# Transposed projection of q and k, two chunks at a time, in a linear-attention and FFN kernel

## Chip, cores, metric

One Trainium2 chip, one core of it. The metric is device time in microseconds (us) of one launch, the median over runs.

## What is computed

One sequence of 1,024 tokens, model width 256, f32. Attention is linear and causal, 16 query heads over 4 key and value heads of width 128, followed by a gated FFN with ternary weights; both have a residual and a layernorm behind them.

```
q = x @ Wq.T ; k = x @ Wk.T ; v = x @ Wv.T          # 16, 4 and 4 heads of 128
q = q*cos + rotate_half(q)*sin ; k the same         # rotary, rotate_half = [-x[64:], x[:64]]
qf = elu(q) + 1 ; kf = elu(k) + 1                   # = min(exp(.), 1) + relu(.)
state += kf (outer) v ; z += kf                     # running over the tokens
out = (qf . state) / (qf . z + 1e-6)
x = layernorm(x + out @ Wo.T)
w1q, w3q, w2q = ternary(w1, w3, w2)                 # scale = mean |w|, hidden 682
x = layernorm(x + (silu(x @ w1q.T) * (x @ w3q.T)) @ w2q.T)
```

## The kernel before

Every product that feeds a sum of f32 accuracy is done in fp32r as three matmuls, low x high, high x high and high x low. The high part is a ScalarE copy to fp32r, the low part a subtraction on VectorE or GpSimd. Attention itself (scores times values, q times state, k times values) is plain f32.

The 1,024 tokens are eight chunks of 128. A unit is k, v or one of four groups of four q heads: 512 columns. `project(c, u)` keeps the chunk of x stationary (128 tokens wide) and moves 512 columns of weight: six matmuls a unit, and the result has the tokens on the partitions. `rotate` (L867, L871) multiplies it on VectorE by the cosines and, with halves exchanged, by the sines; `add_rotation` (L1234) adds both on GpSimd; `turn_q` (L425) then turns each q head by a TensorE transpose, since `scores` wants q and k transposed. ScalarE takes exp and relu from PSUM (L674, L675), VectorE joins them (`make_qf`, L890), `q_high` on ScalarE and `q_low` on GpSimd (L1238) split the result. k is rotated and made a feature in natural form, used so for the state, and turned by `turn_k` (L434) for the scores.

A slot is one chunk and one group; 32 slots, chunk after chunk, groups inside. Each engine has its own instruction stream whose order is written out by hand, and waits on semaphores that count steps. TensorE's slot is the following; the projections in it are those of the next chunk.

```
turn_q(c, g + 1) if g < GROUPS - 1 else turn_q(c + LOOP, 0)
scores(c, g, par)
turn_attn(*before(c, g))
for u in IN_SLOT[g]:          # [["k", 0], ["v", 1], [2], [3]]
    project(c + LOOP, u)
if g == 2:
    turn_k(c + LOOP, 1 - par)
attend(c, g, par)
out_project(*before(c, g))
```

`attend` (L461, L464, L467) is eight f32 matmuls of 129 columns and one that updates the state. `turn_attn` (L477) and `out_project` (L490) handle the slot before. VectorE's slot is mask of the scores (L897), low split of the turned attention (L919), feature of the next q, rotations of the next chunk, and normalise (L904 to L914). Chunks 1 to 6 are in a hardware loop of three rounds, chunk 0 and chunk 7 are written out. The first chunk's projections are made in f32 from the raw weights (L411), before those are split.

All DMAs are issued by SyncE: x transposed, weights piece by piece (512 KB each) into seven places that are used again, and the FFN weights (L353 to L358) once the places are free. ScalarE sums |w1| and |w2|, VectorE |w3|, in the last slot of chunk 0, and TensorE adds them over the partitions (L586) ahead of chunk 1. The ternary weights are made by a comparison on GpSimd and another on VectorE (L993) in chunk 7.

The FFN works on two halves of 512 tokens: `hidden` (L516) makes h1 and h3 of one of six hidden blocks (114 or 112 wide) with eight matmuls of 512 columns, then tanh (L747), silu (L1014), gate (L1023), high and low split, and `down` (L533) adds the block into four tiles. The first half begins in chunk 7. `residual2`, the statistics, power on GpSimd and the normalisation end the kernel.

## Time and profile before

| what | value |
|---|---|
| three runs | 299.9, 299.16, 296.6 us, median 299.16 |
| the profiled execution, first to last instruction | 295.7 us |
| TensorE busy | 272.6 us, 92% |
| VectorE busy | 229.7 us, 78% |
| ScalarE busy | 126.8 us, 43% |
| GpSimd busy | 146.3 us, 49% |
| mean granted TensorE clock | 0.985 |
| read from HBM, written | 10.35 MB, 1.05 MB |

For the profiled execution the page gives only its span from first to last instruction, 295.7 us, and no time of its own; it stands 0.9 us below the lowest run and 3.5 us below the median. Busy time of TensorE is modelled with overlapping matmuls, so the distance between starts says what a matmul costs.

### The profile page before, as it was taken

What the parts mean: (1) busy time and instruction counts of PE and PEld (TensorE: products, weight loads), DVE (VectorE), ACT (ScalarE), POOL (GpSimd) and SP (SyncE); (2) the same over time, 40 slices, a digit from 0 to 9 for tenths busy, and PEclk for the clock granted to TensorE, in tenths of its full rate; (3) what the DMA queues carried; (4) which work ended last, traced back from release to release, by engine and by line L of the source; (5) the groups of instructions that cost most, each with busy time, mean ns of one, the idle gap of its engine ahead of it and who ended that gap; (6) DMA issues with size and microseconds to landing.
All of it is one profiled execution on the core that took longest, in us unless ns stands there. A gap on an engine that the chain in (4) does not pass through costs nothing. (4 is left out here: it accounts for less than half of the span.)

```text
span 295.7 us, 5394 instructions
## 1 busy us (share of the span) xinstructions
PE 272.6 (92%) x1800; PEld 237.7 (80%) x1800; DVE 229.7 (78%) x456; ACT 126.8 (43%) x223; POOL 146.3 (49%) x114
## 2 busy tenths in 40 slices
PE   5999885999999999999999999999999889999970
PEld 4456675889998999999999999999998769797760
DVE  1899987787778778867886787778778896975784
ACT  3655765153335342544244424433543434233434
POOL 0698888934444435533553355335437386143322
PEclk9999999899999999999999999999999999999996
DMA  7994071000000000000000000000000000000004
GB/s 226 389 359 147 0 248 39 0 0 4 0 2 0 2 0 0 0 0 0 0 0 0 0 0 0 0 0 0 0 0 0 2 1 0 3 0 0 2 0 143
DMA packets 8031, 11.59 MB, mean 39 GB/s; under 512 B 422, under 2 KB 5584, under 8 KB 8016
## 3 DMA queue, kind: packets, MB, share of 16 engines
q1 hardware_dynamic: 8016, 11.40, 11.5%
q8 instruction: 8, 0.13, 0.2%
q14 instruction: 7, 0.06, 0.1%
HBM read 10.35 MB, written 1.05 MB: 39 GB/s over the span
## 5 line engine op out<-in xcount | busy, mean ns | idle before, releaser
L1238 POOL TENSOR_TENSOR q_lo<-qf,q_hi 128x512 fp32r<-128x512 f32 x32 | 41.4, 1295 | 95.3 <-ACT q_hi L655 95.3
L674 ACT ACTIVATE q_exp<-ps 128x512 f32<-128x512 f32 x32 | 19.1, 597 | 71.5 <-PE ps L425 70.8
L461 PE MATMUL ps<-v,probs 128*128 128x129 f32 x256 | 47.7, 276 | 1.8 <-DVE probs L897 1.8
L1234 POOL TENSOR_TENSOR q_rot<-rope_cos,rope_sin 128x512 f32<-128x512 f32 x32 | 45.8, 1432 | 0.5 <-DVE rope_sin L871 0.2
L464 PE MATMUL ps<-state,qf 128*128 128x129 f32 x224 | 43.3, 275 | 0.0
L461 PEld LDWEIGHTS ps<-v,probs 128*128 128x128 f32 x256 | 39.0, 191 | 3.7 <-DVE probs L897 2.3
L655 ACT ACTIVATE q_hi<-qf 128x512 fp32r<-128x512 f32 x32 | 20.2, 632 | 49.9 <-DVE qf L890 49.9
L490 PE MATMUL ps<-wo_hi,at_lo 128*128 128x256 f32 x128 | 38.4, 300 | 1.8 <-DVE wo_lo L850 1.1
L394 PE MATMUL ps<-w_hi,xc_lo 128*128 128x512 f32 x84 | 36.0, 429 | 0.1
L897 DVE TENSOR_TENSOR probs<-ps,const 128x512 f32<-128x512 f32 x32 | 22.1, 690 | 18.0 <-PE ps L447 18.0
L490 PE MATMUL ps<-wo_lo,at_hi 128*128 128x256 f32 x128 | 35.7, 279 | 0.0
L490 PE MATMUL ps<-wo_hi,at_hi 128*128 128x256 f32 x128 | 35.6, 278 | 0.0
L464 PEld LDWEIGHTS ps<-state,qf 128*128 128x128 f32 x224 | 34.0, 192 | 0.0
L394 PE MATMUL ps<-w_hi,xc_hi 128*128 128x512 f32 x84 | 33.8, 402 | 0.0
L394 PE MATMUL ps<-w_lo,xc_hi 128*128 128x512 f32 x84 | 33.5, 399 | 0.0
L867 DVE TENSOR_TENSOR rope_cos<-ps,const 128x512 f32<-128x512 f32 x40 | 27.4, 684 | 4.4 <-PE ps L394 3.6
L919 DVE TENSOR_TENSOR at_lo<-ps,at_hi 128x512 fp32r<-128x512 f32 x32 | 22.0, 688 | 10.1 <-ACT at_hi L655 10.1
L871 DVE TENSOR_TENSOR rope_sin<-ps,const 128x512 f32<-128x512 f32 x40 | 27.2, 679 | 0.0
L890 DVE SCALAR_TENSOR_TENSOR qf<-q_exp,q_relu 128x512 f32<-128x512 f32 x32 | 26.9, 840 | 0.2 <-ACT q_relu L675 0.2
L490 PEld LDWEIGHTS ps<-wo_hi,at_lo 128*128 128x128 f32 x128 | 24.2, 189 | 2.4 <-DVE wo_lo L850 1.3
L490 PEld LDWEIGHTS ps<-wo_hi,at_hi 128*128 128x128 f32 x128 | 24.2, 189 | 0.0
L490 PEld LDWEIGHTS ps<-wo_lo,at_hi 128*128 128x128 f32 x128 | 24.1, 188 | 0.0
(120 smaller groups left out, 596.5 us busy)
## 6 DMA issues: line engine op xcount, KB each, us to landing
raw_ffn<-wq_t SPq DMA_DIRECT2D x3, 512.0 KB, 7.6
raw<-wo_t SPq DMA_DIRECT2D x3, 512.0 KB, 9.1
raw_ffn<-w_t SPq DMA_DIRECT2D x2, 682.0 KB, 4.9
x_all<-x_seq SPq DMA_DIRECT2D x1, 1024.0 KB, 9.9
out<-x_all SPq DMA_DIRECT2D x8, 128.0 KB, 1.8
xt_all<-x_t SPq DMA_DIRECT2D x1, 896.0 KB, 10.1
const<-tables SPq DMA_DIRECT2D x1, 672.0 KB, 11.3
raw_ffn<-w_t SPq DMA_DIRECT2D x1, 570.0 KB
```

The source lines that it names most:

```text
L394: last = nc.tensor.matmul(bank(u), xp[:, k, :], wp[:, k, :], start=(k == 0 and n == 0), stop=(k == KT - 1 and n == 2))
L461: last = nc.tensor.matmul(o, probs[:, h * P:(h + 1) * P], v1[par][:, g, 0:VW], start=True, stop=no_state)
L464: last = nc.tensor.matmul(o, qf[g % 2][:, h * P:(h + 1) * P], state[:, g, 0:VW], start=False, stop=True)
L490: last = nc.tensor.matmul(y_ps, ap[:, h * P:(h + 1) * P], wp[:, hh, :], start=(hh == 0 and n == 0), stop=(hh == HEADS - 1 and n == 2))
L655: return nc.scalar.activation(out_ap, in_ap, ACT.Copy)
L867: nc.vector.tensor_tensor(rc[b][:, :].rearrange("p (a e) -> p a e", e=HALF), src, cos.unsqueeze(1).to_broadcast([P, 2 * REP, HALF]), ALU.mult)
L871: last = nc.vector.tensor_tensor(rs[b][:, :].rearrange(halves, t=2, e=HALF), bank(u).rearrange(halves, t=2, e=HALF)[:, :, ::-1, :], sin.to ...
L890: ends(nc.vector.scalar_tensor_tensor(qf[g % 2][:, :], q_exp[:, :], 1.0, q_relu[:, :], ALU.min, ALU.add), v_qf)
L897: ends(nc.vector.tensor_tensor(probs[:, :].rearrange(hq, h=REP), score_ps.rearrange(hq, h=REP), causal.unsqueeze(1).to_broadcast([P, REP, P]),
L919: ends(nc.vector.tensor_tensor(at_lo[:, :], at_ps, at_hi[:, :].bitcast(F32), ALU.subtract), v_al)
L1234: ends(nc.gpsimd.tensor_tensor(dst[:, :], rc[b][:, :], rs[b][:, :], ALU.add), st)
L1238: ends(nc.gpsimd.tensor_tensor(q_lo[:, :], qf[g % 2][:, :], q_hi[:, :].bitcast(F32), ALU.subtract), g_ql)
```

## The change

q and k are projected already transposed, for a pair of chunks (256 tokens). The weight is now the stationary operand, 128 columns at a time, and 256 columns of transposed x move past it: 24 matmuls a unit and pair. The weights' rows are reordered on the host (`by_halves`) so that a block of 128 rows holds the first halves, or the second halves, of two heads. The rotation is then: VectorE multiplies the whole unit (1,024 columns) by cosines and, with the blocks exchanged, by sines; two half steps on GpSimd subtract and add; and four DMAs from on-chip memory to on-chip memory (`turn_unit`, issued by SyncE) put the halves of each head together. `turn_q` is gone. k's natural form is now what has to be made: `turn_k` turns it and ScalarE copies it. exp and relu read the turned unit from on-chip memory and write in place.

The slots run pair, group, chunk of the pair. Projections of the next pair are spread over the eight slots; v is projected by chunk. q_hi and q_lo have two buffers. In a slot TensorE does scores, projection, output of two slots back, turns of x1 and k, attend, and the attention turn of one slot back. Layernorm 1 works on two chunks at a time.

The FFN works on four blocks of 256 tokens, 24 steps of `hidden` with eight matmuls of 256 columns; the first block is in the slots 26 to 31. Both comparisons of w1 and w3 are on VectorE, in slot 23. The loops are all written out. `dynamic_dma_scratch_size` is 1024.

```diff
-            def turn_q(c, g, first=False):
-                for h in range(REP):
-                    last = nc.tensor.transpose(turn_ps[:, h * P:(h + 1) * P],
-                                               q_rot[g][:, h * HD:(h + 1) * HD], ident)
...
+            def turn_unit(u):
+                sp.wait_ge(r_add, 2 * (u + 1))
+                if u == 2:
+                    sp.wait_ge(v_qf, 1)
+                elif u in (3, 4):
+                    sp.wait_ge(v_qf, u - 1)
+                elif u > 4:
+                    sp.wait_ge(v_qf, u)
+                dst = turned(u).rearrange("p (r h) t -> p r h t", h=2)
+                for half in range(2):
+                    for h in range(2):
+                        sp.dma_start(dst[half * HALF:(half + 1) * HALF, :, h, :],
+                                     rot[h * HALF:(h + 1) * HALF, half, :, :]).then_inc(s_turn[u % 2], 16)
...
+            turn_unit(0)
+            load_piece(6)
+            turn_unit(1)
+            load_xt(1)
+            load_cs(1)
+            for i in (7, 8, 9):
+                wait_split(sp, [Q1, Q2, Q3][i - 7])
+                load_piece(i)
+            turn_unit(2)
+            turn_unit(3)
+            turn_unit(4)
+            sp.wait_ge(v_qf, 4)
+            sp.dma_start(x_all[:, :, :], x_seq.rearrange("(c p) d -> p c d", p=P)).then_inc(s_x, 16)
+            for i in (6, 7, 8, 9):
+                wait_split(sp, i)
...
+            for pair in range(PAIRS):
+                if pair:
+                    turn_unit(unit(pair, 3))
+                    turn_unit(unit(pair, 4))
+                if pair + 2 < PAIRS:
+                    sp.wait_ge(v_x, pair + 1)
+                    sp.wait_ge(a_x, pair + 1)
+                    load_xt(pair + 2)
+                    sp.wait_ge(v_rot, unit(pair, 4) + 1)
+                    load_cs(pair + 2)
+                if pair + 1 < PAIRS:
+                    for r in range(3):
+                        turn_unit(unit(pair + 1, r))
...
+            def project(u, a):
+                pair, r = divmod(u, UNITS)
+                if a == 0:
+                    pe.wait_ge(a_x, pair + 1)
+                    pe.wait_ge(v_x, pair + 1)
+                    pe.wait_ge(v_rot, u - 1 if u < UNITS - 1 else u)
+                for t in range(2):
+                    at = (2 * a + t) * P
+                    for k in range(KT):
+                        for m, (wp, xp) in enumerate([(hi, xl), (hi, xh), (lo, xh)]):
+                            last = nc.tensor.matmul(dst[:, a, t, :], wp[:, k, at:at + P], xp[:, k, :],
+                                                    start=(k == 0 and m == 0), stop=(k == KT - 1 and m == 2))
...
+                if j == 0:
+                    if pair:
+                        project(unit(pair, 3), 1)
+                    project_v(2 * pair + 1)
+                elif j == 1:
+                    project(unit(pair, 4), 0)
+                    project(unit(pair, 4), 1)
+                elif j == 2 and more:
+                    project_v(2 * pair + 2)
+                    if pair:
+                        project(nxt, 0)
+                elif j == 3 and more:
+                    if pair == 0:
+                        project(nxt, 0)
+                    project(nxt, 1)
+                elif j == 4 and more:
+                    project(nxt + 1, 0)
+                    project(nxt + 1, 1)
+                elif j in (5, 6) and more:
+                    project(nxt + 2, j - 5)
+                elif j == 7 and more:
+                    project(nxt + 3, 0)
...
+            def exp_relu(u):
+                act.wait_ge(s_turn[u % 2], 64 * (u // 2 + 1))
...
+                nc.scalar.activation(dst[:, :, :], turned(u), ACT.Exp)
+                nc.scalar.activation(turned(u), turned(u), ACT.Relu).then_inc(a_ex, 1)
...
+                if n >= 2:
+                    split_attn(n - 2)
+                if j == 0:
+                    if pair:
+                        exp_relu(unit(pair, 2))
+                    copy_v(2 * pair + 1)
+                if n == 1:
+                    exp_relu(2)
+                if j == 2:
+                    exp_relu(unit(pair, 3))
+                    if more:
+                        copy_v(2 * pair + 2)
+                if j == 4:
+                    exp_relu(unit(pair, 4))
+                if j == 5 and more:
+                    exp_relu(nxt)
+                if j == 6 and more:
+                    exp_relu(nxt + 1)
+                    k_high(pair + 1)
+                if n == 0:
+                    split_x(1)
+                    split_weight(K)
+                    split_weight(Q0)
+                if n in (1, 2, 3):
+                    split_weight(n + 6)
+                if n == 6:
+                    sum_weights()
+                if n + 1 < SLOTS:
+                    q_high(n + 1)
...
+            def rotate(u):
+                dve.wait_ge(p_u, u + 1)
+                if u:
+                    dve.wait_ge(r_add, 2 * u)
...
+                if j == 4 and more:
+                    add_unit(nxt)
+                if j == 5 and more:
+                    add_unit(nxt + 1)
+                if j == 7 and more:
+                    add_unit(nxt + 2)
+                if n + 1 < SLOTS:
+                    q_low(n + 1)
+                if n in (0, 1, 2):
+                    add_unit(n + 2)
```

The diff shows in turn SyncE's `turn_unit` and its order (where the FFN weights are left out between two parts), TensorE's `project` and the part of its slot in which `j` is the slot's place in the pair and `nxt` the next pair's first unit, ScalarE's `exp_relu` and slot, VectorE's `rotate`, and GpSimd's slot. VectorE's slot 4 of the first pair is normalise, low split, mask, the feature of q's fourth group, the rotation of the next pair's second unit and `split_weight(9)`.

Semaphores in it: `r_add` counts half adds, `v_rot` rotated units, `v_qf` features, `s_turn` landed turns by parity of the unit, `a_kn` ScalarE's copies of natural k.

## Rows read from the trace of the kernel before

**Rows 1.** The page, first part: busy time of each engine, share, instructions.
```profile
PE 272.6 (92%) x1800; PEld 237.7 (80%) x1800; DVE 229.7 (78%) x456; ACT 126.8 (43%) x223; POOL 146.3 (49%) x114
```

**Rows 2.** Busy us of each engine in two stretches, then clock, DMA.
```profile
20.00:50.10 30.10, 24.28 (x153) 20.27 (x152) 28.03 (x46) 18.19 (x31) 25.80 (x15) 1.00 0.41 131
50.10:79.10 29.00, 29.00 (x192) 26.26 (x193) 21.93 (x49) 11.86 (x22) 14.31 (x11) 0.94 0.01 2
```

**Rows 3.** Timeline of TensorE, 90 to 122 us: start, length, what.
```profile
90.54 0.39 PE L394 MATMUL ps<-w_lo,xc_hi 128*128 128x512 f32 x1
...
92.64 0.40 PE L394 MATMUL ps<-w_lo,xc_hi 128*128 128x512 f32 x1
92.87 0.38 PE L505 MATMUL ps<-const,raw 128*128 128x128 f32 x2
...
95.34 0.28 PE L490 MATMUL ps<-wo_lo,at_hi 128*128 128x256 f32 x1
...
96.37 0.28 PE L490 MATMUL ps<-wo_lo,at_hi 128*128 128x256 f32 x1
96.50 0.60 PE L425 MATMUL ps<-const,q_rot 128*128 128x128 f32 x4
96.85 0.48 PE L447 MATMUL ps<-q_hi,kt_lo 128*128 128x512 f32 x1
97.17 0.40 PE L447 MATMUL ps<-q_hi,kt_hi 128*128 128x512 f32 x1
...
106.27 0.38 PE L461 MATMUL ps<-v,probs 128*128 128x129 f32 x2
...
108.20 0.37 PE L490 MATMUL ps<-wo_hi,at_lo 128*128 128x256 f32 x1
...
121.82 0.38 PE L505 MATMUL ps<-const,raw 128*128 128x128 f32 x2
```

**Rows 4.** Timeline of the start, weight loads of the first chunk.
```profile
8.54 0.19 PEld L411 LDWEIGHTS ps<-raw,xt_all 128*128 128x128 f32 x1 [0.24 <-issue]
...
8.97 0.19 PEld L411 LDWEIGHTS ps<-raw,xt_all 128*128 128x128 f32 x1 [0.24 <-issue]
```

**Rows 5.** Groups by line and form: busy us, mean ns, idle before.
```profile
L1234 POOL TENSOR_TENSOR q_rot<-rope_cos,rope_sin 128x512 f32<-128x512 f32 x32 | 45.8, 1432 | 0.5 <-DVE rope_sin L871 0.2
L1238 POOL TENSOR_TENSOR q_lo<-qf,q_hi 128x512 fp32r<-128x512 f32 x32 | 41.4, 1295 | 95.3 <-ACT q_hi L655 95.3
...
L850 DVE TENSOR_TENSOR w_lo<-raw_ffn,w_hi 128x1024 fp32r<-128x1024 f32 x2 | 3.4, 1718 | 0.0
...
L655 ACT ACTIVATE wo_hi<-raw 128x1024 fp32r<-128x1024 f32 x3 | 3.0, 1047 | 0.0
L1222 POOL TENSOR_TENSOR w_lo<-raw,w_hi 128x1024 fp32r<-128x1024 f32 x1 | 2.8, 2818 | 0.0
L850 DVE TENSOR_TENSOR w_lo<-raw,w_hi 128x1024 fp32r<-128x1024 f32 x2 | 2.4, 1220 | 2.7 <-ACT w_hi L655 2.7
```

**Rows 6.** Timeline of SyncE, issues of the FFN weights.
```profile
36.45 0.37 SPq L353 DMA_DIRECT2D raw_ffn<-w_t  x1
...
37.84 2.56 SPq L358 DMA_DIRECT2D raw_ffn<-w_t  x1
```

**Rows 7.** DMA issues: count, KB each, median us from issue to landing.
```profile
out<-x_all SPq DMA_DIRECT2D x8, 128.0 KB, 1.8
```

**Rows 8.** Timeline, 32 to 62 us, ScalarE's wait for the last weights.
```profile
47.48 1.27 ACT L735 ACTIVATE x1t_hi<-raw_ffn 114x1280 fp32r<-114x1280 f32 x1 [1.60 <-DMA raw_ffn<-w_t]
```

**Rows 9.** Timeline of TensorE, 49 to 62 us, behind a wait.
```profile
49.64 0.36 PE L586 MATMUL ps<-wsum,ones 128*128 128x4 f32 x2 [2.87 <-ACT x1t_hi L738]
...
53.05 0.63 PE L394 MATMUL ps<-w_lo,xc_hi 128*128 128x512 f32 x1
53.48 0.63 PE L394 MATMUL ps<-w_hi,xc_lo 128*128 128x512 f32 x1
```

**Rows 10.** Timeline of the end, the last matmuls.
```profile
287.02 0.74 PE L533 MATMUL ps<-w_hi,w_lo 112*128 112x256 f32 x4 [0.57 <-DVE w_lo L1005]
```

## What the change should do to the time

> **What bounds the kernel now.** I read the busy table first: TensorE is busy 92% of the span [rows 1]. Then the stretches, to see where the other 8% lies: from 20 to 50.1 us TensorE works 24.3 of 30.1 us, in the chunk after that 29.0 of 29.0, with VectorE at 21.9 [rows 2]. So from 50 us on TensorE is the bound, and ahead of 50 us the kernel pays for its start. Then TensorE's own timeline of one steady chunk [rows 3]. Busy times overlap there, so the price of a matmul is the distance between starts: a 512-column fp32r matmul 0.233 us (ten of them from 90.54 to 92.64), a 256-column one 0.1144 (95.34 to 96.37, nine steps), a group of four transposes 0.35, the first fp32r matmul behind transposes 0.32, that is 0.09 more than a later one, an attend step 1.93 (106.27 to 108.20), a chunk 28.95 (92.87 to 121.82). A 512-column f32 matmul of the first chunk is two records 0.43 apart [rows 4], 0.86 in all. From the last matmuls at 287.0 to the end of the span are 8.7 us of residual, layernorm and stores [rows 10].
>
> **TensorE's work after the change.** q turns: 32 slots x 0.35 = 11.2 us go, and nothing hides behind them now, so this is gained at the bound. Switches from f32 to fp32r: three per slot today (q turn to scores, attn turn to projection, attend to output), one afterwards (attn turn to scores): 32 x 2 x 0.09 = 5.5 us go, at most. Projections: 252 x 0.233 = 58.8 becomes 48 x 0.233 + 432 x 0.1144 = 60.6, 1.8 more. Raw products: 12 x 0.86 = 10.3 becomes 16 x 0.43 = 6.9, 3.4 less. Hidden layers: 96 x 0.233 = 22.4 becomes 192 x 0.1144 = 22.0. Attention, output and down projections are unchanged. Sum: 18 us less. A pair of chunks: 8 slots of 4.47 (scores 0.79, output 1.37, attend 1.95, turn 0.36), two V of 1.40, five units of 24 x 0.1144 = 2.75, turns of k and x1 1.2: 53.5 against 57.9.
>
> The Trainium skill ("TensorE: Matmul & The Clock Gate", Back-to-back issue gap) says that the spacing of a stream is set by weight load and matmul together, so that narrow matmuls cost more per column than wide ones; that speaks against twice the weight loads here, and by it the units would cost more than half a wide matmul each. The trace disagrees for 256 against 512 columns: 0.1144 against 0.233, a new weight in both [rows 3].
>
> **The steady pairs.** VectorE: two chunks cost 43.9 us today [rows 2]; the k low split goes to GpSimd, the wide forms save some fixed cost (1.22 for 1024 columns [rows 5]), about 41 of 53.5. GpSimd: ten half adds of 1.43, eight q splits of 1.30 and one k split of 2.8 [rows 5], 28 of 53.5. ScalarE: five pairs exp and relu of 2 x 1.05 [rows 5] and the old copies, under 30. The turn of a unit is four DMAs: issues 0.46 apart (36.45 to 37.84, three steps) [rows 6], the last lands 1.8 us after its issue, the row of a 128 KB store [rows 7]: 3.5 us from the second half add to landed. No row shows an on-chip transfer; I bound it by 2.5 and 5. In the steady slots its chain (product, two adds, turn, exp and relu, feature, q high, q low) starts one to two slots ahead, and each slot has 5.9 to 7.6 us, so it hides; the closest is the slot of the third unit, where VectorE ends 0.4 to 0.9 us late and the slot's slack is 1.1. I give it nothing there, up to 2 us a pair for the range.
>
> **The first pair is where it doesn't hide.** Here the adds are issued behind q_low(n+1) on GpSimd, exp and relu of the next unit stand ahead of q_high(n+1) on ScalarE, and the weight splits stand in between. I lay the chain out with rotate 2.4, an add pair 2.6, turn 3.5, exp and relu 2.0, feature 1.2, q_high 0.6, q_low 1.3 [rows 5].
> Start: K lands at about 6, raw product 3.45, rotate and half adds, turn(0) done at 16.5; exp, feature, k high; turn(1) waits for add_half(1,0) behind GpSimd's splits of V and Q1 (2.8 us and more each) and is done at 21.8; ScalarE copies k only after exp_relu(1), project(3) waits for that copy (a_kn 2): first scores at 27.7. Before it was 19.4.
> Slot 0: ScalarE does copy_v, split_x, K, Q0 and only then q_high(1), 33.9; q_low(1) 35.2; add(2) 37.8; turn(2) 41.3; TensorE does scores(1) at 35.3, then project(4) waits for rotate(3), which waits for add(2): 40.3.
> Slot 1: exp_relu(2) 43.3, q_high(2) 45.2, q_low(2) 46.5, scores(2); add(3) 49.1, turn(3) 52.6.
> Slot 2: exp_relu(3) 54.6, copy_v and a split, q_high(3) 56.7, scores(3) at 58.0; add(4) comes behind q_low(3): 60.6, turn(4) 64.1.
> Slots 3 and 4: TensorE runs through: scores(4) 65.3, scores(5) 71.7. add(5) is done at 66.7.
> Slot 5: SyncE is in order, and turn_unit(5) stands behind the four FFN weight loads, which wait for the low split of piece 9, VectorE's last in slot 4, at 73.4. Today the same loads are issued from 36.45 [rows 6] and the last is waited for until 47.48 [rows 8]: 11 us. Behind them come xt(2), cos_sin(2) and the turn, 1 MB at the rate of the start: landed at about 86. ScalarE waits there with exp_relu(5) ahead of q_high(6): 88.6, scores(6) 89.9 where TensorE was ready at 79.
> Slot 6: add(6) and turn(6) 92.1, exp_relu(6) 94.1, k_high 95.1, the weight sums 3.3 (2,900 columns at 1.05 per 1,024, and their read-outs), q_high(7) 99.0, scores(7) 100.3. End of the pair 106.6.
> By then TensorE has done 60 us of its 244 and stood 46; today at 50.1 it has done 35 and stood 15. So the start costs 31 us more, against 18 saved.
>
> The Trainium skill ("DMA: Bandwidth & Descriptors", Queues, rings and completion order) says that all DMAs issued by one engine go through that engine's rings and are consumed in ring order. Without it the turn would land 3.5 us after its issue at 76.1, at 79.6, and the end would come 6.4 us earlier; its issue order alone, which is the program's, costs the rest.
>
> **The rest of it.** From 106.6: 184 us of TensorE work. Later waits: ternary of w1 and w3, now with both comparisons on VectorE, in slot 23, and of w2 in slot 26, ahead of the first gates: 2.0; split_x1 behind the gates in slot 28 ahead of turn_attn: 1.7; steady 1.0; then down(12) waiting for its low gate 1.6, x1 of the last pair (residual, stats, power, two rows of x1, turn, two splits) 3.8, the last gate 2.7. Together 12.8; today some 8. End from the last matmul 8.5. Clock: after the 2.9 us wait at 49.64 TensorE ran eight matmuls at 0.43 instead of 0.233 [rows 9], at the granted level of 1.2 GHz, 1.5 us lost. Most such dips will fall in the first pair, where TensorE waits anyway; one, behind slot 6, counts: 1.5.
> Span: 106.6 + 184 + 12.8 + 8.5 + 1.5 = 313.4, against 295.7. The runs lie 0.9 to 4.2 above the traced span, the median 3.5; I add 2: **315 us**, 5% over the median of before.
>
> **Rivals.**
> A, the turns are quick and pass the loads: turns of 2.5 us save 1 in each of three serial turns, a landing at 79.6 saves 6.4, end 304 to 306. For it: nothing in the rows; it is the bound of the unseen transfer. Against: a store alone took 1.8 from issue to landing [rows 7] and four have to be issued.
> B, the other side, faster: TensorE's 18 us decide and the first pair costs no more than now. The mechanism is the slot order: project(2) and (3) are done ahead of the first scores and the chain of units would run a slot ahead. It decides if q_high(n+1) is free within some 3 us of scores(n); then 295.7 - 18 + 2 = 280 plus 3, and partly so 290. Against it stands program order on three engines: exp_relu ahead of q_high, q_low ahead of the adds, the FFN loads ahead of turn(5).
> C, VectorE becomes the bound in the steady pairs: its features now read SBUF beside a busy GpSimd; a split of 1024 columns took 1.72 beside it instead of 1.22 [rows 5]. Five features a pair at twice the price, and turns at 5 us, bring slots 3, 4 and 6 past their slack: 3 us a pair, 9 in all, end 324.
> D, weight loads exposed: each of 624 narrow matmuls at the 0.19 us of a load [rows 4] instead of 0.1144 is 47 us, end 362; the steady rows are against it [rows 3]. It is the rule of the Trainium skill ("TensorE: Matmul & The Clock Gate", Back-to-back issue gap) taken to its end.
> E, the turn isn't covered or isn't one transfer of 3.5 but of 6 or more: it adds up to 2.5 x 3 in the first pair: inside the upper range.
>
> **How the numbers follow.** Main case 0.64 (308 to 322), A 0.12, B 0.12 (of it a quarter lands within 1%), C and E 0.10, D 0.02. The range takes in A and C and leaves out B, D and the ends: 300 to 326. One per cent is what a measurement of this kernel can tell. Faster by over 1%: 0.10; within 1%: 0.08 (the slow edge of B, the fast edge of A); slower: 0.82.
>
> **What would show it.** Right: TensorE's pair period near 53.5 us in the middle; no matmul of project slower than 0.115 apart; TensorE idle before scores(2), (3), (6), (7), released by q_low and behind it by exp_relu; ScalarE waiting for a turn DMA for over 8 us around 80; the middle pairs without waits. Wrong: a first pair that ends before 90 us; pair periods above 56 us; a turn under 2.5 or over 5 us from its last add.

## The result and the profile after

The kernel after the change takes **357.98 us** (median of 4 runs, 356.69 to 359.58), the kernel before 298.19 (4 runs, 296.6 to 299.9): ratio 1.202, 95% interval 1.195 to 1.209. The forecast said 315, range 300 to 326. The direction was right, and the first pair is where most is lost, but the size wasn't right, and the middle pairs and the end lose as well: the profiled span is 357.7 us where the sum gave 313.4, 44.3 more.

The page of the kernel after: busy time of each engine, then TensorE's busy tenths and granted clock in 40 slices. Against [rows 1] TensorE's busy time is up by 7.7 us, although the transposes of q are gone, and its share fell from 92 to 78%.

```profile
PE 280.3 (78%) x2004; PEld 264.1 (74%) x2004; DVE 224.9 (63%) x397; ACT 129.4 (36%) x204; POOL 143.4 (40%) x115
...
PE   6917569399207499999879999988996989977671
...
PEclk9985859689857699999999999999997899999696
```

The slices say where to look: two bad stretches, the first third and the end, with a quiet middle. So I cut the span at the first scores matmul of each pair of chunks. Windows of after (length, busy of each engine, granted clock, DMA share, GB/s): first pair, second, third, the last pair's attention, the end.

```profile
36.00:129.50 93.50, 57.14 (x367) 53.35 (x366) 45.25 (x69) 29.48 (x42) 30.27 (x22) 0.76 0.28 72
129.50:188.70 59.20, 55.77 (x445) 53.53 (x443) 44.14 (x80) 22.73 (x33) 27.27 (x20) 1.00 0.20 50
188.70:247.40 58.70, 55.84 (x444) 53.27 (x442) 45.99 (x75) 22.70 (x33) 29.56 (x20) 1.00 0.21 49
247.40:313.50 66.10, 61.31 (x471) 59.14 (x471) 47.70 (x98) 25.89 (x48) 29.31 (x27) 0.95 0.10 25
313.50:357.70 44.20, 27.28 (x186) 24.50 (x184) 22.39 (x62) 14.27 (x32) 11.44 (x16) 0.85 0.06 18
```

The windows of before that answer to the second line (two steady chunks) and to the last (from the end of the last attend on):

```profile
79.10:137.00 57.90, 57.90 (x414) 53.02 (x414) 45.15 (x95) 23.69 (x44) 25.41 (x23) 1.00 0.00 1
...
251.90:295.70 43.80, 33.76 (x200) 27.46 (x199) 31.23 (x69) 16.21 (x28) 13.69 (x13) 0.94 0.08 25
```

The miss has three terms: the first pair ends, with the start of scores(8), at 129.5 instead of 106.6 (22.9), two middle pairs take 117.9 instead of 107.0 (10.9), and from there to the end 110.3 instead of 99.8 (10.5). A pair no longer gains anything: 59.0 us, of which TensorE stands 3.2, against 57.9 without a wait. The end takes as long as before with 6.5 us less busy time in it.

TensorE's timeline, scores(0) to scores(8), the first matmul of each (in brackets the idle time ahead of it). The forecast had 27.7, 35.3, 46.5, 58.0, 65.3, 71.7, 89.9, 100.3 and 106.6.

```profile
36.19 0.63 PE L443 MATMUL ps<-q_hi,kt_lo 128*128 128x512 f32 x1
43.85 0.71 PE L443 MATMUL ps<-q_hi,kt_lo 128*128 128x512 f32 x1 [3.88 <-issue]
56.51 0.48 PE L443 MATMUL ps<-q_hi,kt_lo 128*128 128x512 f32 x1
68.58 0.77 PE L443 MATMUL ps<-q_hi,kt_lo 128*128 128x512 f32 x1 [6.80 <-issue]
78.65 0.48 PE L443 MATMUL ps<-q_hi,kt_lo 128*128 128x512 f32 x1
85.18 0.48 PE L443 MATMUL ps<-q_hi,kt_lo 128*128 128x512 f32 x1
109.39 0.76 PE L443 MATMUL ps<-q_hi,kt_lo 128*128 128x512 f32 x1 [17.49 <-issue]
120.85 0.76 PE L443 MATMUL ps<-q_hi,kt_lo 128*128 128x512 f32 x1 [4.48 <-issue]
129.49 0.48 PE L443 MATMUL ps<-q_hi,kt_lo 128*128 128x512 f32 x1
```

The lag grows 8.5, 8.5, 10.0, 10.6, 13.4, 13.5, 19.5, 20.6, 22.9: a third at the first scores, then some at nearly each turn, and 6 at the FFN loads.

SyncE around those loads: four FFN weights, the next xt and cos_sin, then the turn of unit 5. In [rows 6] the same loads were issued from 36.45.

```profile
86.18 0.37 SPq L330 DMA_DIRECT2D raw_ffn<-w_t  x1
...
88.18 2.02 SPq L337 DMA_DIRECT2D raw_ffn<-w_t  x1
...
93.58 3.48 SPq L306 DMA_DIRECT2D turned<-rot  x4
```

The chain that ended last, in order of time, at the same place: the turn lands at 104.45, 18.3 us after SyncE came to the loads.

```profile
96.37 8.08 DMA turned<-rot
```

The same chain in a middle pair, where everything was to be hidden. It is one loop: exp and relu, feature, and then the next turn, which waits for that feature because it goes into the same tile. The scores at the end of it (slot 15) use a q that was turned long before; its high split only stands behind exp and relu of the next pair's unit in ScalarE's order.

```profile
169.01 1.05 ACT turned L675
...
170.09 1.70 DVE kft L878
...
171.85 0.59 SPq L306
...
173.79 3.35 DMA turned<-rot
...
178.12 1.04 ACT turned L675
...
180.02 0.62 ACT q_hi L648
...
182.08 0.93 PE ps L443 x3
```

From the issue at 171.85 to exp, at 177.16 in ScalarE's timeline, is 5.3 us, and TensorE stands 2.42 us ahead of 182.08. The issues are 0.64 apart, not 0.46 as in [rows 6], and the last of four lands 3.35 us later, in the median 2.4, not 1.8 as in [rows 7]. The page's DMA issues:

```profile
turned<-rot SPq DMA_DIRECT2D x72, 128.0 KB, 2.4
```

### The profile page after: what moved, and what is told of

The parts are those of the page before. It is cut to its first block, busy times and chain, and to the rows that moved or that the text cites. A ratio compares the mean times of both kernels' runs of the same rounds, so it can differ in the third digit from the quotient of the medians.

```text
span 357.7 us, 5342 instructions
## 1 busy us (share of the span) xinstructions
PE 280.3 (78%) x2004; PEld 264.1 (74%) x2004; DVE 224.9 (63%) x397; ACT 129.4 (36%) x204; POOL 143.4 (40%) x115
## 4 chain that ended last, share of the span: by engine, by line
PE 38%; DVE 15%; issue 14%; ACT 9%; DMA 7%; SPq 7%; POOL 5%; POOLq 0%; ACTq 0%; DVEq 0%
PE ps L496 8%; PE ps L387 7%; DMA turned<-rot 7%; SPq L306 5%; PE ps L524 4%; PE ps L464 4%; PE ps L462 4%; PE ps L443 4%; ACT turned L675 3%; PE ps L540 2%; PE ps L482 2%; POOL rot L1172 2%; DVE qf L878 2%; DVE by_sin L999 2%; POOL w_lo L1166 2%
## 5 line engine op out<-in xcount | busy, mean ns | idle before, releaser
L1172 POOL TENSOR_TENSOR rot<-by_cos,by_sin 128x512 f32<-128x512 f32 x37 | 49.2, 1348 | 57.0 <-DMA turned<-rot 44.6
L387 PE MATMUL ps<-xc_lo,w_hi 128*128 128x256 f32 x144 | 45.1, 314 | 5.4 <-issue 3.4
L443 PE MATMUL ps<-q_hi,kt_lo 128*128 128x512 f32 x32 | 16.5, 515 | 38.9 <-issue 38.9
L387 PE MATMUL ps<-xc_hi,w_hi 128*128 128x256 f32 x144 | 44.5, 309 | 0.0
L387 PE MATMUL ps<-xc_hi,w_lo 128*128 128x256 f32 x144 | 44.5, 309 | 0.0
L387 PEld LDWEIGHTS ps<-xc_lo,w_hi 128*128 128x128 f32 x144 | 31.6, 220 | 8.4 <-issue 5.0
L860 DVE TENSOR_TENSOR by_cos<-ps,cos_sin 128x1024 f32<-128x1024 f32 x20 | 24.4, 1221 | 14.6 <-PE ps L387 8.6
L387 PEld LDWEIGHTS ps<-xc_hi,w_hi 128*128 128x128 f32 x144 | 31.6, 220 | 1.0
L387 PEld LDWEIGHTS ps<-xc_hi,w_lo 128*128 128x128 f32 x144 | 31.5, 219 | 0.0
L524 PE MATMUL ps<-x1t_lo,w_hi 128*114 128x256 f32 (+1 forms) x96 | 27.0, 310 | 1.5 <-DVE x1t_lo L946 1.5
L524 PE MATMUL ps<-x1t_hi,w_hi 128*114 128x256 f32 (+1 forms) x96 | 26.8, 308 | 0.0
```

What stands on the lines that cost most here:

```text
L387: last = nc.tensor.matmul(dst[:, a, t, :], wp[:, k, at:at + P], xp[:, k, :], start=(k == 0 and m == 0), stop=(k == KT - 1 and m == 2))
L443: last = nc.tensor.matmul(score_ps, kp, qp, start=(m == 0), stop=(m == 2))
L524: last = nc.tensor.matmul(h_ps(i)[0:n, w, :], T[:, k, j * HW:j * HW + n], xp[:, k, at:at + PT], start=(k == 0 and m == 0), stop=(k == KT - ...
L860: nc.vector.tensor_tensor(by_cos[:, :, :, :].rearrange("p a r t -> p (a r) t"), src.rearrange("p a r t -> p (a r) t"), cos, ALU.mult)
L1172: nc.gpsimd.tensor_tensor(rot[:, a, :, :], by_cos[:, a, :, :], by_sin[:, a, :, :], ALU.add if a else ALU.subtract).then_inc(r_add, 1)
```

## The experiments

The first runs take away, one by one, what I held responsible; the spans are compared, since the stretches are read from them (after 357.7, before 295.7).

**The FFN loads.** SyncE issues them behind the first three turns of the second pair; the absolute sums move from slot 6 to slots 9 and 10.

```diff
-            for i in (6, 7, 8, 9):
-                wait_split(sp, i)
-            sp.dma_start(raw1.rearrange("p (k n) -> p k n", k=KT), ...
...
                 if pair + 1 < PAIRS:
                     for r in range(3):
                         turn_unit(unit(pair + 1, r))
+                if pair == 0:
+                    for i in (6, 7, 8, 9):
+                        wait_split(sp, i)
+                    sp.dma_start(raw1.rearrange("p (k n) -> p k n", k=KT), ...
```

> The four FFN weight loads stand behind the turns of units 5, 6 and 7 on SyncE; the sums of |w| move from slot 6 to slots 9 and 10. My theory (SyncE's order holds turn(5), and ScalarE's exp_relu(5) ahead of q_high(6) passes it on): the wait of 17.5 us ahead of scores(6) falls to 2 or 3, slot 7's by the sums' 3.3 us, and the span falls by 15 to 19 us from 357.7, to about 340. Rival (the fifth turn would be late anyway, for the adds on GpSimd): under 5 us.

335.76 us, ratio 1.128 (1.114 to 1.142); span 334.2, 23.5 less. Scores(8) starts at 107.3 instead of 129.5. The run moves two things, and the starts of the scores tell them apart: from scores(5) to scores(6) are 6.9 us instead of 24.2, 17.3 less, which is the wait behind the loads, and from scores(6) to scores(7) 8.1 instead of 11.5, the 3.3 us of the sums. Both mechanisms were right and the first somewhat dearer than expected.

**The order on ScalarE and GpSimd.** q_high(n+1) ahead of exp and relu, q_low(n+1) ahead of the half adds (except in slot 1).

```diff
+                if n != 1 and n + 1 < SLOTS:
+                    q_high(n + 1)
                 if j == 0:
                     if pair:
                         exp_relu(unit(pair, 2))
```

> q_high(n+1) and q_low(n+1) stand ahead of exp_relu and of the half adds in all slots but slot 1; FFN loads as in the changed kernel. Theory (program order makes each odd slot of the first pair wait for a turn that it doesn't need): scores(1), (3) and (7) come earlier, 8 + 6 + 4 us, and scores(6) no longer waits for turn(5), since q_high(6) needs only the feature of unit 4; but feature(5) is then waited for on VectorE ahead of mask(6), so part of the 17.5 us stays. Together 20 to 30 us, to 328 to 338. Rival (the chain of turns itself decides, order nothing): under 6 us.

349.18 us, 1.173 (1.158 to 1.188); span 347.7, 10 less: half of what was expected. TensorE's longest wait from 80 to 125 us of this run:

```profile
PE ps L496 <- DVE at_lo L919: 17.4, 3, 14.5
```

Scores(6) now starts at 84.1, but the wait for the turn behind the loads is only pushed on to the next consumer, 14.5 us ahead of the output projection. The order alone didn't bring the transfer earlier.

**Both of these edits.**

> Both edits. Theory: 30 to 38 us, to 320 to 328, since the first pair then waits only for real turns. Rival (chain of turns decides): as the late loads alone, about 340.

331.02 us, 1.112 (1.098 to 1.126); span 329.1, 28.6 less, of 33.5 if the two added up. Still 33 over before. The middle pairs take 59.2 and 59.9 us here, no less than in the kernel after, so ScalarE's order isn't what costs there: the late turn only holds another consumer. The later edits of the kernel after start from this version.

**No turns at all.** Exp and relu read rot itself; the turn DMAs are left out (so q and k stay unturned and the output isn't the reference's). The half adds still wait for the single rot tile, now until relu has read it instead of until the turn has: GpSimd stands 43.9 us for that, against 44.6 for the turns in the kernel after, and 5.6 in the next run, where the order is changed too.

```diff
-                for half in range(2):
-                    for h in range(2):
-                        sp.dma_start(dst[half * HALF:(half + 1) * HALF, :, h, :], ...
-                nc.scalar.activation(dst[:, :, :], turned(u), ACT.Exp)
+                nc.scalar.activation(dst[:, :, :], rotated, ACT.Exp)
```

> The turns by DMA are left out: exp and relu read the rotated halves where they lie, so the output isn't the reference's (heads' halves stay unexchanged between tiles); all else, order included, stays. It prices everything that hangs on the turns. Theory (turn of 5.3 us in each of some five serial steps of the first pair, FFN loads holding turn(5), 3 us a middle pair, and the low clock behind the waits): 357.7 falls by 27 + 15 + 6 + 3, to about 305. Rival (VectorE slowed beside GpSimd and the FFN in small blocks cost the most): not below 335.

329.26 us, 1.106 (1.092 to 1.121); span 328.1, 29.6 less, between the two expectations. This takes away the turns with all that stood behind them in SyncE's order, the wait behind the FFN loads too.

The same on top of the version with order and loads changed:

> Late FFN loads, q_high and q_low ahead, and the turns by DMA left out (output not the reference's): the floor of the changed kernel once turns and order are both away. Without turns alone it ran in 329.3, with order and loads alone in 331.0. If the two are the same loss counted twice (the turns cost only through the order), about 322 to 327. If they add, about 302. Either way what is left over 297.6 is none of the turns' doing: VectorE beside GpSimd at the start, matmuls dearer than I took them, the FFN in small blocks.

321.52 us, 1.080 (1.062 to 1.097); span 319.1. So the turns cost 10.0 on top of the other two, and with all three away 23.4 of the 62.0 remain. Its windows show where: first pair, two middle pairs, last pair, end.

```profile
32.30:92.90 60.60, 50.16 (x363) 47.08 (x364) 45.84 (x68) 25.91 (x35) 34.08 (x22) 0.91 0.09 29
92.90:149.80 56.90, 55.77 (x446) 53.58 (x444) 43.83 (x82) 25.84 (x39) 28.69 (x20) 1.00 0.14 46
149.80:205.70 55.90, 55.19 (x443) 53.22 (x441) 44.75 (x74) 22.13 (x32) 30.17 (x20) 1.00 0.01 1
205.70:274.90 69.20, 61.46 (x474) 59.07 (x472) 49.58 (x98) 26.40 (x49) 29.02 (x28) 0.95 0.02 5
274.90:319.10 44.20, 27.29 (x187) 24.50 (x184) 22.36 (x62) 14.28 (x32) 11.46 (x16) 0.85 0.06 19
```

The kernel before has its first scores at 19.38 and those of its third, fifth and seventh chunk at 81.10, 138.98 and 196.87. Its windows that answer to the first and the fourth line:

```profile
19.40:81.10 61.70, 55.88 (x367) 49.04 (x365) 52.24 (x100) 30.43 (x53) 42.71 (x27) 0.97 0.21 68
...
196.90:251.90 55.00, 52.23 (x371) 47.08 (x369) 43.66 (x82) 22.25 (x40) 29.66 (x22) 1.00 0.00 1
```

The first scores stand at 32.3 against 19.4 (12.9 more), the first pair itself takes 60.6 against 61.7 (1.1 less), the middle pairs 112.8 against 115.8 (3.0 less), and all behind them 113.4 against 98.8 (14.6 more, of which TensorE's busy time is 2.8). The saving exists, 1.5 us a pair, between a start ahead of the first scores and a last pair with its end that lose it many times over.

**The saving by itself.** The kernel before without its transposes of q (exp and relu read the rotated q, so the output isn't the reference's).

```diff
-                nc.scalar.activation(q_exp[:, :], turn_ps, ACT.Exp)
+                nc.scalar.activation(q_exp[:, :], q_rot[g][:, :], ACT.Exp)
```

> The kernel before without its q turns on TensorE: exp and relu read the rotated q from on-chip memory, so q goes into the scores unturned and the output isn't the reference's. It prices what the change takes away. My ledger: 32 x 0.35 for the transposes and 32 x 0.09 for one switch from f32 to fp32r behind them, 14 us, and at a steady period of 25.5 to 26 us where TensorE is the bound: 281 to 286 against 297. Rival (the chain through VectorE takes over, as it waits more the shorter the slots are): under 7 us.

288.26 us, 0.969 (0.964 to 0.974); span 286.3, 9.4 less. The same slot of two chunks in its TensorE timeline:

```profile
94.54 0.39 PE L436 MATMUL ps<-q_hi,kt_lo 128*128 128x512 f32 x1
...
121.82 0.39 PE L436 MATMUL ps<-q_hi,kt_lo 128*128 128x512 f32 x1
```

27.28 us against 28.98 before (96.85 to 125.83), 0.42 a slot, where the ledger has 0.44 (the 0.35 and one switch of 0.09). Over 32 slots that would be 13.6; only 9.4 come, between the theory and its rival; what is missing is missing at the two ends.

**Narrow matmuls.** The kernel before with each 512-column projection and hidden matmul as two of 256.

```diff
+                for w in (slice(0, GW // 2), slice(GW // 2, GW)):
...
-                            last = nc.tensor.matmul(bank(u), xp[:, k, :], wp[:, k, :], ...
+                            last = nc.tensor.matmul(bank(u)[:, w], xp[:, k, :], wp[:, k, w], ...
```

> The kernel before, with each 512-column matmul of the projections and the FFN's hidden layers made as two of 256 columns, the same work with 348 more matmuls and weight loads. By the distances in the trace of before (0.1144 against 0.233) 0 to -2 us; by the distance in the changed kernel (0.1196 in its projections) +2.2 us; by the rule that weight load and matmul set the distance together, 10 us or more slower.

298.81 us, 1.005 (1.001 to 1.009): 1.5 us. Rival D gave 362, closest of all to the measured time, by a mechanism that this run rules out for 256 columns, as does the 0.119 us of a projection matmul in the kernel after. The weight load is there to be seen, but it hides: TensorE's weight loads are busy 56.47 of 57.90 us in two chunks of it (53.02 before) and the chunks take no longer.

```profile
79.10:137.00 57.90, 57.90 (x483) 56.47 (x483) 44.56 (x95) 23.67 (x44) 25.37 (x22) 1.00 0.00 1
```

**The sums in the kernel before,** moved into chunk 1, to see whether its own wait for the FFN weights [rows 9] can be had back.

```diff
-            slot(0, 3, 0, x1=False, sum_weights=True)
-            sum_w2()
+            slot(0, 3, 0, x1=False)
+            slot(LOOP, 0, 1)
+            ...
+            sum_w1()
```

> The kernel before, with the sums of the FFN weights and the matmul that adds them moved from the end of chunk 0 to chunk 1, one more pair of chunks written out. The 2.9 us wait at 49.64, the gap before it, and the 1.5 us at the lower clock behind it go: 3 to 5 us faster, ratio 0.983 to 0.990. Rival (the waits only move to chunk 1, since ScalarE's sums hold q_high): no change.

300.25 us, 1.008 (1.004 to 1.012): 0.8% slower where 1 to 1.7% faster was expected. The theory falls. In the windows of this run the second chunk, which took the sums, has 29.2 us instead of 30.6, but the one behind it 33.2 instead of 28.9; GpSimd's comparison for the ternary w1 (3.73 us from 89.62) has moved there with them. What holds TensorE there wasn't followed further.

**GpSimd quiet at the start.** On the version with order and loads: its splits of three weight pieces wait for the first features.

```diff
-            for i in (Q2, Q3, 6):
+            pool.wait_ge(v_qf, 1)
+            split_weight(Q2)
+            pool.wait_ge(v_qf, 2)
+            pool.wait_ge(v_ql, 1)
+            for i in (Q3, 6):
```

> As order and late loads (331.0), and GpSimd makes the low parts of the pieces Q2, Q3 and 6 only after the first two features and the first q low split of VectorE. Theory (those VectorE steps took 3.2, 3.4 and 2.2 us for 1,024 columns instead of 1.2 since GpSimd runs beside them): scores(0) 3 to 5 us earlier than 35.7, though project(3) then waits for Q2's low part; the end 2 to 4 us earlier. Rival (they are slow for another reason): steps as long as before, end the same or later.

330.84 us, against 331.02: nothing. VectorE's first two features took 3.24 and 3.37 us in the kernel after; here:

```profile
23.89 1.22 DVE L881 SCALAR_TENSOR_TENSOR kft<-kft,turned 128x1024 f32<-128x1024 f32 x1 [1.27 <-ACT turned L676]
...
30.14 1.22 DVE L881 SCALAR_TENSOR_TENSOR qf<-qf,x_all 128x1024 f32<-128x1024 f32 x1 [1.51 <-ACT x_all L676]
```

```profile
28.11 1.06 ACT L675 ACTIVATE qf<-x_all 128x1024 f32<-128x1024 f32 x1 [1.91 <-DMA x_all<-rot]
```

So the slow features were the price of GpSimd working beside them. Still scores(0) came at 36.4: project(3) stands ahead of it, waits for the copies of k behind exp_relu(1), and then takes 5.3 us at the low clock. And exp of unit 1 started at 28.11 instead of 27.81. In the version compared with, it follows k_high, which waits for the slow feature; here it waits 1.9 us for the turn of unit 1. Two chains end there within 0.3 us of each other, and this edit shortened one.

**A second rot tile in the first pair,** for units 1 and 3.

```diff
+        rot_odd = x_all[:, 4:8, :].rearrange("p (a r) t -> p a r t", a=2)
-                    pool.wait_ge(s_turn[(u - 1) % 2], 64 * ((u - 1) // 2 + 1))
-                nc.gpsimd.tensor_tensor(rot[:, a, :, :], ...
+                nc.gpsimd.tensor_tensor(rot_of(u)[:, a, :, :], ...
```

> The version with both the queue and the order changed (331.0 us), where units 1 and 3 of the first pair get a rot tile of their own (in a stretch of x_all that isn't loaded yet), so that their half adds no longer wait until the turn of the unit before has left the single tile. In the kernel after, the half add of unit 1 began at 21.73, with the landing of turn 0, and turn 1 landed at 27.9. Theory (the single tile makes turns serial): that add starts at about 19.6, turn 1 and with it project(3) and scores(0) come 2 us earlier, and the whole is 2 us shorter, 329. Rival (GpSimd's weight splits or SyncE's weight loads hold turn 1 anyway): scores(0) within 0.5 us, total unchanged.

329.64 us, 1.109 (1.103 to 1.116), against 331.02 and 1.112: the intervals overlap. The half add of unit 1 did start at 19.86, but scores(0) did not come earlier (36.6):

```profile
27.37 1.06 ACT L654 ACTIVATE kt_hi<-kft 128x1024 fp32r<-128x1024 f32 x1 [2.41 <-DVE kft L884]
28.33 1.04 ACT L680 ACTIVATE qf<-x_all 128x1024 f32<-128x1024 f32 x1
```

ScalarE's order holds it: exp of unit 1 stands behind k_high, which waits for the slow feature, the other of the two chains. Taken alone, the quick feature and the early add each leave the other in place; both together weren't tried.

**Two issuers.** From unit 2 on, two of the four DMAs of a turn are issued by GpSimd.

```diff
+                for h in range(2):
+                    nc.gpsimd.dma_start(dst[HALF:P, :, h, :], rot[h * HALF:(h + 1) * HALF, 1, :, :]) ...
```

> The same version, where from unit 2 on two of the four DMAs of a turn are issued by GpSimd behind its own half adds, and two by SyncE. Theory (a turn is bound by its four issues of 0.64 us): 1.3 us less from the last add to the start of exp in each, and of the 9.5 us that taking the turns away gave, 3 to 4 come back: 327 to 328. Rival (an issue holds GpSimd as long or longer, and q_low waits behind it, or a DMA issued there lands later): no gain or slower, 331 to 336.

333.28 us, 1.120 (1.113 to 1.126): slower by 2, though the intervals overlap here too. In any case no gain. The turn of unit 2, GpSimd and then ScalarE:

```profile
39.58 3.85 POOL L1181 TENSOR_TENSOR rot<-by_cos,by_sin 128x512 f32<-128x512 f32 x2 [3.04 <-DVE by_sin L872]
43.73 1.38 POOL L1191 DMA_DIRECT2D turned<-rot  x2 [0.31 <-POOL rot L1181]
```

```profile
47.89 1.06 ACT L681 ACTIVATE qf<-turned 128x1024 f32<-128x1024 f32 x1 [6.95 <-DMA turned<-rot]
```

The adds end at 43.43 and exp starts at 47.89; with one issuer the same steps were 43.45 and 47.85. With half as many issues in a row the DMAs issued by GpSimd took 3.2 us to land instead of 2.4. The theory that a turn is bound by its issues falls: 4.4 us stay from the last add to exp.

**The start.** Project(4) waits for rotate(2) alone, and VectorE makes the half adds of unit 2.

```diff
-                    pe.wait_ge(v_rot, u - 1 if u < UNITS - 1 else u)
+                    pe.wait_ge(v_rot, u - 1 if u < UNITS else u)
...
                         rotate(2)
+                        add_half(2, 0)
+                        add_half(2, 1)
```

> The same version, where the start differs: project(4) waits for rotate(2) alone, whose banks it takes, and no longer for rotate(3), and the two half adds of unit 2 are VectorE's (0.69 us each there, against 1.9 on GpSimd behind its weight splits). Theory (slots 0 to 2 are a chain add, turn, exp, feature with TensorE idle, 15.5 us between scores(1) and scores(2)): unit 2 is ready some 2.5 us earlier, project(4) runs inside the wait: scores(2) 4 us earlier and the whole 3 to 5 us shorter, 326 to 328. Rival (a later turn or the weight pieces set slots 3 to 6 anyway): scores(2) moves and scores(8) doesn't, 330 to 331.

329.72 us, 1.108 (1.101 to 1.114), again an overlap. Scores(2) came at 52.3 instead of 54.3 and scores(8) at 96.8 instead of 99.5, but slot 15 then took 10.9 instead of 9.4: of the 2.7 us more than half is given back, and the span is 1.4 shorter.

**The tail.** VectorE makes the low gates from i = 12 on; the first gates stand ahead of the second ternary split.

```diff
+            def late_gate(i):
+                gates(i)
+                dve.wait_ge(f_gh, i + 1)
+                nc.vector.tensor_tensor(g_lo[i % 2][0:n, :], gate[i % 2][0:n, :], ...
```

> The version with both the queue and the order changed, whose last stretch still has TensorE waiting 11.9 us in 9 waits for the low part of a gate (3.5 of it in slot 27). Here VectorE makes the low gates from i = 12 on, each right behind its gate, and the first two gates go ahead of the second ternary split. Theory (the smaller FFN blocks leave one gate of 256 columns between two down projections, so each hop TensorE to ScalarE, VectorE, ScalarE, GpSimd is on the path): a low gate falls from 0.7 us to 0.4 and one hop goes, about 0.5 us in each of 12 gates, 4 us, and 1 to 1.5 us in slot 27: 4 to 6 us off the 331.0 of that version. Rival (VectorE, at half its time in that stretch, holds up the residual and the statistics instead): within 1 us.

330.53 us, 1.110 (1.103 to 1.117): nothing, as the rival had it. Slot 27 is 2.0 us shorter (10.64 against 12.66); from scores(31) to the end it is 54.2 instead of 51.9. TensorE's waits ahead of the down projections after 225 us stayed (11.9 us before the edit, put down to GpSimd's low gates); 9.0 are now for VectorE's low gates, and the one in slot 27 is for the second ternary split, which the edit put behind the first gates:

```profile
PE ps L541 <- DVE w_hi L1015: 9.0, 7, 2.3
PE ps L541 <- DVE w_lo L987: 3.2, 1, 3.2
```

Both edits at once:

> Both of these edits at once. If they act on separate stretches the gains add: 321 to 325, still 7 to 9% over the kernel before. If either gain is given back, no better than the better of the two.

330.79 us, 1.109 (1.101 to 1.117): no better than the better of the two. No version beats the kernel before.

## Why the prediction was wrong

Three terms of the sum failed: the start and first pair at 106.6 us, the middle pairs at 53.5 each with turns that hide, and the 99.8 from there to the end. Two of the prediction's own signs of being wrong stood in the trace, pair periods above 56 us (59.2 and 58.7) and a turn of over 5 us (5.3).

**Right.** The bound moved from TensorE's work to the first pair's chain; the q turn's price in the ledger, 0.44 us a slot against 0.42; narrow matmuls near the price of [rows 3] (0.119 in after, 137.76 to 137.88 below, against 0.1144); the FFN loads ahead of turn(5) as the largest single wait; the order on ScalarE and GpSimd as the next.

```profile
137.76 0.28 PE L387 MATMUL ps<-xc_hi,w_hi 128*128 128x256 f32 x1
137.88 0.28 PE L387 MATMUL ps<-xc_hi,w_lo 128*128 128x256 f32 x1
```

**Wrong, first pair (22.9).** (1) Ahead of any turn 4.1 us are lost: SyncE issues turn(0) at 17.13, where 16.5 less the turn's 3.5 is 13.0. The first raw product, costed at 3.45, lasted from 5.76 to 11.4 (why, no run looked into), and the two half adds of unit 0 on VectorE took 3.24 us beside a split on GpSimd (13.56 to 15.95), where one alone later takes 0.69:

```profile
13.86 3.24 DVE L869 TENSOR_TENSOR rot<-by_cos,by_sin 128x512 f32<-128x512 f32 x2
...
21.68 0.69 DVE L869 TENSOR_TENSOR rot<-by_cos,by_sin 128x512 f32<-128x512 f32 x1 [2.13 <-DMA turned<-rot]
```

(2) The turn: 3.5 forecast, bounds 2.5 to 5; measured 4.4 to 5.3 from its first issue to exp, 4.4 even with two issuers. I took 1.8 from a store that wrote to memory [rows 7] and 0.46 from loads of other sizes [rows 6]; the upper bound was the nearer one. (3) The single rot tile: the half adds of the next unit wait for the turn to have left it. The forecast followed program order and left this wait out. It delayed the add of unit 1 from about 19.9 to 21.7. In the profile after, such waits are 44.6 us of GpSimd's idle time, but 20.7 of that is the turn behind the FFN loads, and with order and loads changed 11.7 are left. (4) The clock: project(3) was costed at 2.75 us and took 5.3, from 30.90 to 36.19, at a granted clock of 0.50, the 1.2 GHz level, behind a row of long waits; the pair's mean clock is 0.76. I had written that those dips fall where TensorE waits anyway; but these matmuls are on the path, ahead of scores(0). (5) The FFN loads: SyncE was at them at 86.2 instead of 73.4, which is the lag of slot 4, and from there the turn took 18.3 us to land instead of 12.6.

The slow VectorE features beside GpSimd (3.24 for 1.2) were rival C's mechanism in another place. They are real, but taking them away alone moved nothing; the half adds of unit 0 stayed slow in all later runs too (1.5 to 4.0 us for both). The Trainium skill ("SBUF — State Buffer", Who interferes with whom) says that a VectorE instruction with two SBUF inputs contends with a GpSimd instruction that reads SBUF; the trace agrees: 3.24 us beside the splits, 1.22 without them.

**Wrong, middle pairs (10.9, 5.5 each).** 2.3 of each is the ledger: TensorE is busy 55.8, not 53.5. A slot's fixed part was 4.57 instead of 4.47 and a unit 2.86 instead of 2.75, which makes 1.4; the rest isn't placed. The other 3.2 are waits that I set at none: turn, exp, feature and the next turn form a loop through one turned tile (171.85 to 182.08 above). Rival C had 3 us a pair, from features at twice their price and turns of 5 us. The features took 1.23 to 1.98 us in these pairs instead of 1.22; without turns the pairs took 56.9 and 55.9, so it was its turns more than its features. The point that I named as closest, the third unit with its slack of 1.1, wasn't the one; it was the first q unit behind k, whose turn waits for k's feature, and which ScalarE's order puts ahead of a high split that scores needs.

**Wrong, the end (10.5).** The list of waits was right in kind: ternary in slot 27, 3.2 instead of 2.0; turn_attn behind x1, 1.3 instead of 1.7; x1 of the last pair 1.5 instead of 3.8. Missing was that with blocks of 256 tokens each down projection has one short hidden matmul group between itself and the gate that it waits for. TensorE's waits from 313.5 to the end:

```profile
PE ps L540 <- POOL w_hi L1208: 8.5, 8, 1.5
PE ps L524 <- DVE x1t_lo L946: 1.5, 1, 1.5
```

Of the gates I had 1.6 and 2.7. But all waits of the last two windows together are 16.5 us, 3.7 over the 12.8 forecast. The greater part of the miss is in TensorE's busy time: 88.6 us in them, where the ledger left 77 and the clock term 1.5. The clock at the end is 0.85; one row of 22 hidden matmuls, from 336.19 to 340.88 behind the wait for x1, ran 0.213 apart, 2.1 us over the full clock. How the rest of the busy time divides isn't worked out. That blocks of 512 would take these waits away is argued from the kernel before, whose end has more work in the same time; no run changed the block alone.

**What is settled.** Of the 62.0 us between the spans, runs account for 38.6: loads, sums and order 28.6, then turns 10.0; taken away first, the turns are 29.6 and the others 9.0, so the two causes overlap and the sum is firmer than its parts. The 23.4 that remain are located: 12.9 ahead of the first scores and 14.6 in the last pair and the end, with 4.1 gained between. Their causes are read from traces; the five edits that aimed at single links gave at most 1.4 us in the median or cost 2, so none of these links is the cause alone. Which links together would free the start, and which the last pair and the end, stays open.

## What to carry to other kernels

Before moving a step from a full engine to a DMA, write down each tile that the DMA reads and writes, and who waits for it to be free: the transfer's time then counts in a loop, not once. A start-up chain must be summed with the clock that TensorE has behind waits, and with the queue position of every transfer in it; when one cause is taken away, look for where the wait comes up next before calling it won. A forecast whose number is near the measured one may still rest on the wrong mechanism, as rival D's did.

## What the runs showed of the hardware

- An on-chip transfer of a unit (four DMAs of 128 KB) took 4.4 to 5.3 us from first issue to the start of the waiting ScalarE, the one behind the FFN loads apart; each issue held SyncE 0.6 us; with two issuers the total was the same. The Trainium skill ("SBUF — State Buffer", The DMA setup-cost knee) says that each transfer pays a roughly fixed 2 us whatever its size; the 2.4 us from the last issue to landing agree, but they are only half of what ScalarE waits for.
- A 1,024-column VectorE instruction of two SBUF inputs took 3.2 to 3.4 us beside GpSimd's splits and 1.22 without; two of 512 columns took 3.24 beside a split, and one without it 0.69.
- A 256-column fp32r matmul with a new weight cost 0.119 us at full clock and 0.2125 at a granted clock of 0.50; two of them cost 0.239 against 0.233 for one of 512 columns.
- The low level (1.2 GHz) stood behind TensorE's long waits: mean granted clocks of 0.76 in the first pair and 0.85 at the end, against 1.00 in the middle pairs.
